# Three re-orderings in a two-layer transformer kernel: where gathers, a linear attention and the last norms stand in the engines' lists

**Profile.** The page is one execution under the profiler, slowest core; times in us unless marked ns, Lnnn a source line. Parts: engine busy times, 40 slices in busy tenths (PEclk is TensorE's granted clock), DMA queues, the critical chain, the costliest instruction groups (busy, mean ns, idle before and its releaser), DMA issues.

```text
span 695.7 us, 13707 instructions
## 1 busy us (share of the span) xinstructions
PE 595.3 (86%) x5096; PEld 449.7 (65%) x5096; DVE 461.4 (66%) x930; ACT 380.9 (55%) x690; POOL 376.3 (54%) x248
## 2 busy tenths in 40 slices
PE   3557888986988847669999999999999999998876
PEld 3355778876977724546776766666657667576754
DVE  5876673371597223786898895688965889764263
ACT  4236645368545416336777674766656667646331
POOL 4482235004771285446999784589745898633010
PEclk9978999999999968888999999999999999999999
DMA  9934468576784110000110110100100111001001
GB/s 278 311 111 142 115 187 231 141 198 181 189 252 115 58 49 16 1 15 17 32 33 17 32 29 5 25 19 22 33 16 16 25 24 27 22 13 51 1 1 31
DMA packets 41148, 53.62 MB, mean 77 GB/s; under 512 B 5061, under 2 KB 29434, under 8 KB 41082
## 3 DMA queue, kind: packets, MB, share of 16 engines
q1 hardware_dynamic: 39034, 48.54, 25.0%
q0 software_dynamic: 2048, 4.20, 2.0%
HBM read 36.09 MB, written 9.18 MB: 65 GB/s over the span
## 4 chain that ended last, share of the span: by engine, by line
PE 58%; DVE 16%; issue 9%; POOL 8%; ACT 7%; DMA 2%; SPq 0%; DVEq 0%; POOLq 0%; ACTq 0%
PE ps L1529 10%; PE ps L1706 6%; PE ps L1682 4%; PE ps L1674 4%; PE ps L1746 4%; PE ps L1794 3%; PE ps L1951 3%; PE ps L1938 3%; PE ps L1939 3%; PE ps L1774 3%; PE ps L1624 3%; PE ps L1712 3%; POOL slot_rows L810 2%; POOL arena L821 2%; DVE arena L1126 2%
## 5 line engine op out<-in xcount | busy, mean ns | idle before, releaser
L1529 PE MATMUL ps<-cst,arena 128*128 128x128 f32 x782 | 121.0, 286 | 44.6 <-DVE arena L1213 10.4
L1529 PEld LDWEIGHTS ps<-cst,arena 128*128 128x128 f32 x782 | 92.0, 146 | 74.9 <-issue 33.4
L840 POOL TENSOR_TENSOR rn<-ssq,cst 128x16 f32<-128x16 f32 x32 | 92.8, 2901 | 42.9 <-DVE ssq L1369 41.5
L847 POOL TENSOR_TENSOR arena<-arena,rn 128x1024 f32<-128x1024 f32 x32 | 72.2, 2256 | 44.9 <-DVE arena L1360 42.4
L834 POOL TENSOR_TENSOR arena<-arena,tabs 128x512 f32<-128x512 f32 x64 | 88.2, 1400 | 4.8 <-ACT arena L935 4.8
L800 POOL TENSOR_TENSOR arena<-arena 128x1152 f32<-128x1152 f32 x14 | 30.4, 2194 | 78.9 <-DVE arena L1213 50.6
L1351 DVE TENSOR_TENSOR arena<-arena,tabs 128x1024 f32<-128x1024 f32 x32 | 45.2, 1411 | 32.4 <-ACT arena L935 32.3
L1706 PE MATMUL ps<-wqkv,arena 128*128 128x512 f32 x128 | 62.7, 614 | 3.5 <-ACT arena L923 2.6
L935 ACT ACTIVATE arena<-ps 128x1024 f32<-128x1024 f32 x32 | 32.8, 1025 | 54.8 <-PE ps L1706 54.8
L1005 ACT ACTIVATE arena<-ps,arena 128x128 f32<-128x128 f32 x184 | 52.4, 369 | 13.1 <-PE ps L1674 12.7
L1682 PE MATMUL ps<-arena 128*128 128x128 f32 x368 | 52.9, 290 | 3.2 <-ACT arena L1011 3.1
(11 more groups left out here) (191 smaller groups left out, 1296.9 us busy)
## 6 DMA issues: line engine op xcount, KB each, us to landing
arena<-in_pack SPq DMA_DIRECT2D x46, 515.0 KB, 3.9
arena<-arena SPq DMA_DIRECT2D x56, 130.0 KB, 2.2
slot_rows<-arena SPq DMA_DIRECT2D x2, 1472.0 KB, 11.8
arena<-slot_rows SPq DMA_DIRECT2D x46, 64.0 KB
out_rows<-arena SPq DMA_DIRECT2D x46, 64.0 KB, 3.5
wqkv<-in_L_ffn_wqkv SPq DMA_DIRECT2D x1, 1536.0 KB
x<-in_x SPq DMA_DIRECT2D x4, 256.0 KB, 4.8
out<-x SPq DMA_DIRECT2D x4, 256.0 KB, 2.5
```

Of the source, the lines that this page charges most:

```text
L840: g.tensor_tensor(rn[:, b % 2], ssq[:, b % 2], mhalf, ALU.pow).then_inc(rn_ready, 1)
L847: g.tensor_tensor(qk, qk, bc(rn[:, b % 2], 2, D1), ALU.mult).then_inc(rotated, 1)
L1529: return nc.tensor.transpose(dst, src, ident)
```

**Old kernel.**

| | before |
|---|---|
| time, median of 3 | 693.53 us |
| the profiled execution's own time | 697.47 us |
| its span | 695.7 us |
| TensorE matmul busy | 595.3 us (86%) |
| VectorE busy | 461.4 us (66%) |
| ScalarE busy | 380.9 us (55%) |
| GpSimd busy | 376.3 us (54%) |
| TensorE in 260 to 290, 290 to 300, 310 to 320 us | granted clock 0.89, 0.66, 0.66 |
| TensorE in 330 to 380 us | busy throughout, granted clock 1.00 |
| GpSimd in 340 to 360 us | busy 9.74 and 9.75 of 10 us |
| 670 to 680 us | TensorE busy 8.19 us of 10, VectorE 5.47 us |

**Task.**

```python
# x: (4, 512, 128), float32
xn = layernorm(x)
x = x + L0_attn(xn) + L0_moe(xn)      # causal linear attention; 8 experts, top 2 per token
xn = layernorm(x)
x = x + L1_attn(xn) + L1_ffn(xn)

# L1_attn (linear attention, 16 heads of 8)
q, k, v = heads(x @ Wq.T + bq), heads(x @ Wk.T + bk), heads(x @ Wv.T + bv)
q, k = exp(q @ R - 0.5 * sum(q * q)), exp(k @ R - 0.5 * sum(k * k))   # of q, k / sqrt(8)
out = (q @ (k.T @ v)) / sum(q)
out = heads_joined(out) @ Wo.T + bo

# L1_ffn: two layers of
x = x + local_attention(rotary(l2norm(shift(x) @ wqkv))) @ wo         # 8 heads of 64, window 64
h = layernorm(shift(x)) @ w1 + b1
x = x + (a * gelu(g)) @ w2 + b2                                       # a, g = halves of h
```

**Change tried.** Ahead of the layers the plan now has one of the second pair's four groups of gathers (four indirect DMAs each); the other three stand "late" in steps 0, 1 and 2. The first pair's linear attention goes one stage a step (before: two), so that its last stage stands in step 6 and not in step 3. Combine and norm of the second pair's batches move about one step later. For the last pair of the last layer, statistics, power, norm and transpose stand in one step and not in two, and the second linear attention's last stages move: batch 3's num and later stages stand behind the norms.

```diff
     experts(SLOT_TILES + 2 - at[0])
-    for b in second:
-        put("gather", b, 0)
-        put("gather", b, 1)
+
+    put("gather", U, 0)
...
-    linear(0, 0, 2, "late")
+    linear(0, 0, 1, "late")
+    for s in range(3):
+        at_step(s, "late", "gather", U + (s + 1) // 2, (s + 1) % 2)
     for b in second:
         u = b - U
-        at_step(u + 1, "late", "combine", b)
-        at_step(u + 1, "late", "norm1_stats", b)
-        at_step(u + 2, "late", "norm1_power", b)
-        at_step(u + 3, "early", "norm1", b)
-        at_step(u + 3, "late", "state_T", b, 0)
+        at_step(u + 2, "mid", "combine", b)
+        at_step(u + 2, "mid", "norm1_stats", b)
+        at_step(u + 3, "early", "norm1_power", b)
+        at_step(u + 3, "late", "norm1", b)
+        at_step(u + 4, "early", "state_T", b, 0)
...
                 at_step(s + 1, "early", "shift", p * U + u, l)
+                if (l, p) == (L - 1, PAIRS - 1):
+
+                    at_step(s + 1, "early", "norm_stats", p * U + u, l)
+                    at_step(s + 1, "early" if u else "late", "norm_power", p * U + u, l)
+                    at_step(s + 1, "late", "norm_h", p * U + u, l)
+                    if u:
+                        for i in range(U):
+                            at_step(s + 1, "early" if i == 0 else "late", "normed_T", p * U + i, l)
+                    continue
...
-                             (s + 3, "early", (("l1_kv", 1),)), (s + 3, "late", (("l1_num", 1), ("l1_oT", 0))),
-                             (s + 4, "early", (("l1_oT", 1),)), (s + 4, "late", (("l1_out", 0),)), (s + 5, "early", (("l1_out", 1),))):
+                             (s + 3, "early", (("l1_kv", 1),)), (s + 3, "late", (("l1_oT", 0),)),
+                             (s + 4, "late", (("l1_out", 0), ("l1_num", 1))), (s + 5, "early", (("l1_oT", 1),)),
+                             (s + 5, "late", (("l1_out", 1),))):
```

**Forecast.** The prediction took GpSimd's in-order list to bound the start and TensorE the running loop. Start 8.5 + 14.6 - 7 = 16 us and end 1 us saved gave 676.5 us, range 667 to 688 us.

**Effect.** The edit cost 1.2% of the run time.

The changed kernel takes 701.25 us (median of 4 runs, 699.56 to 704.01), the kernel before 693.15 us (692.5 to 694.32): 1.0116 times as long, 95% interval 1.0091 to 1.0141, so 8.1 us slower. The profiled execution took 699.56 us, its span is 697.8 us.

The account below looks back on a forecast made before the run.

Parts of the forecast that it names:

- The wait behind the gathers goes: 8.5 us.: Before the layers: with four gathers, not sixteen, ahead of GpSimd's memsets, ScalarE's idle wait of 8.55 us should go.
- Spreading fills the holes of 14.6 us, half comes back as new waits.: First loop steps: spreading linear attention, combine and norm fills GpSimd's idle 8.92 and 5.65 us; 7 us returns as waits.
- What is saved reaches the end through the running loop.: Running loop: TensorE-bound at 8.51 us a step with no work taken from it, so early savings should reach the end.
- At the end about 2 us of waits for 1.: Last batch's norm, now before the hidden layer: about 2 us of waits traded for 1, 1 us saved.
- The strongest way to the other side, 701 us.: Rival, slower 0.08: seven linear-attention steps put a 5.4 us wait into three more, GpSimd's gathers eat early gain; about 701 us.

**Why the prediction was wrong.**

It forecast 676.5 us, 17 faster; the kernel became 8.1 us slower (701.25 against 693.15). Main cause: the loop's start, forecast to gain 16 us, lost 3.7 (696.85 us with the start changed and the end as before), because the places in the steps where the second pair's combine, statistics, norm and transposed state now stand cost 7.5 us (689.33 us with them in their old slots of a step, 696.85 with the new). The end's new order, forecast to gain 1 us, lost another 4.4 (701.25 against 696.85 with the end undone). The pace of one linear-attention stage a step gives 5.7 us back (687.45 us alone), the gathers between the tiles with combine one step later cost 1.9, not clear of noise. -5.7 + 1.9 + 7.5 + 4.4 = 8.1 us, added one after the other in this order. Other orders divide it otherwise: with linear attention still at two stages a step, gathers and new slots together cost 2.3 us (695.45 us), and the new pace beside them gains nothing; the end alone, on the kernel before, costs 6.1. So the 7.5 us of the slots hold at the new pace; why they cost less at the old one stays open, and neither slots nor gathers were tried by themselves.

**"The wait behind the gathers goes: 8.5 us."** Right as a mechanism. ScalarE no longer waits for GpSimd's memsets, and tile 1 begins 8.4 us after tile 0 where it took 26.3. But most of this is not the gathers': with linear attention at one stage a step and all sixteen gathers still ahead, tile 1 comes at 13.96 us, though ScalarE still waits 7.3 us for the memsets. And the gain did not reach the end: the next gathers stand between GpSimd's rotation and scale of tile 0, 5.8 us long (249.3 to 255.1), and TensorE waits 7.2 us for that scale. The kernel with that pace alone has tile 2 at 31.7 us after tile 0, the changed kernel at 29.9: of 17.9 us, some 2 are left two tiles on that the gathers can claim.

**"Spreading fills the holes of 14.6 us, half comes back as new waits."** This is the step that failed. It took idle time of GpSimd for time that the kernel would get, and the half that it gave back was worked out from no row. The holes stayed: GpSimd waits 10.7 and 5.3 us for the normalised tokens, 16.0 together (6.0 and 5.1 with the pace alone). Those tokens come from the same VectorE list, and the change moved the norm back. What was spread on paper still hung on one chain: combine, statistics, power, norm. And the cost of the new slots was not looked at. Combine and statistics "mid" stand ahead of the sums and the normalisation; TensorE stood 6.1 us until VectorE had done them and made what the numerator reads (286.7 to 295.8 us). The state's transpose "early" writes the bank that the scores need, and TensorE waits 3.2 us, twice, until ScalarE has copied it. Each time the granted clock was 0.50 to 0.64 in the stretch behind, TensorE's 1.2 GHz level for part or all of it. Over the first eight tiles its waits sum to 26.1 us where they were 26.0: exchanged, not removed. With the old slots the 6.1 us wait and the two ahead of the scores vanished, but the waits for GpSimd's scale grew from 7.7 to 17.9 us; of the 6.0 us gained up to tile 8, 1.5 were idle time and 4.5 clock, a division that is not steady between executions. That the slots cost 7.5 us is measured, that they do so by these waits and the clock behind them is read from the traces. How the 7.5 us divide among the moves was not tried.

Part of the wait is a collision, some 2.9 us of it. One combine of eight operations took 5.20 us while GpSimd's scale and rotation ran (285.9 to 290.4 us), another 2.30 us while it issued gathers; with the end undone the same one took 5.19 us, with the old slots 2.31. The Trainium skill, GPSIMD Engine Reference, section 1 (Specifications), says that GpSimd's SBUF interfaces are shared with VectorE, with contention for VectorE instructions with two SBUF inputs. Combine has two, and the trace agrees.

**"What is saved reaches the end through the running loop."** Right: from tile 8 to tile 31 the steps before and after agree to 0.1 us. What is lost reaches it just the same.

**"At the end about 2 us of waits for 1."** The sign was wrong, and this step failed too, by a smaller sum. The forecast named the trade, TensorE waiting for the norm ahead of work that it did meanwhile, but took it as worth 1 us. The wait is 3.7 us, and the moved linear stages queue up in one PSUM bank (1.0 and 0.9 us more); all waits there sum to 7.1 us, before 4.6. The projection behind the norm takes 1.72 instead of 0.89 us at the lower clock, but not by the longer wait alone: with the end undone it ran at a granted clock of 0.50 too, behind waits of 1.2 and 0.8 us. The norms in one step cost 2.0 us by themselves (695.3 us), with the moved stages 4.4 to 6.1.

**The strongest way to the other side, 701 us.** Its time was met by luck, its reason was not: it blamed seven steps of linear attention, and that alone made the kernel 5.7 us faster. Its sum does not follow its words either: it takes the early gain of 8.5 us off a loss of 16, though the gathers were to eat that gain; without it the time would be some 709 us.

**What to carry to other kernels.**

When a stage moves to another slot, ask on each engine what now stands behind it and who waits for that: work off the path, put ahead of what frees a PSUM bank, becomes the path. A hole in an engine's time is filled only by ending the wait that makes it; look up the producer, not the free time. Part a bundle of moves before judging it: here one of them alone would have given 5.7 us.

**What the runs showed of the hardware.**

- VectorE's combine operation on 128x128 takes 0.34 us as a rule, and took 1.21, 1.36 and 1.35 in a row while GpSimd ran its scale and rotation; each of the three ended 0.15 us after the GpSimd operation beside it, which looks like waiting for it and not like a slower pace.
- GpSimd's power on 128x16 takes 2.90 us as a rule and took 4.91 and 4.92 (301.12 and 316.65 us) where a VectorE operation with two SBUF inputs had begun 0.2 us ahead of it; at 282.00 us, where the same operation began just behind it, it took 2.94.
- An indirect DMA of 64 KB occupies GpSimd for 0.94 us as a rule (up to 1.80), and the next starts 1.25 us after it. The four between tiles 0 and 1 took 5.8 us of a loop whose step is 8.5.
- After TensorE's idle stretch of 3.7 us ahead of the last norm's transposes, the granted clock was 0.50 (668 to 670 us), and the eight matmuls of the output projection took 1.72 us instead of 0.89. With the end undone it was 0.50 there too, behind waits of 1.2 and 0.8 us.
